# Experts whose first product comes out turned, with weights fetched tile by tile, and a gate cut in two token halves

## The edit

- Experts. The first product is computed as w1[e] transposed times z: w1 in 128-column pieces is the held operand and z the moving one, so h comes out with hidden in the partitions; 32 TensorE instructions over 128 columns stand in the place of 8 over 512. Gelu writes the operand of the second product directly. The eight transposes and the copy go.
- The first weight is no longer kept whole: each tile loads its expert's w1 (1 MB) in one transfer into one of three buffers, 39 loads in this stage instead of 16 of 0.5 MB during attention. A tile's row is loaded whole into one of eight buffers.
- Routing issues the loads of the first tile's w1 and row at its end. The layernorm weights come from those already loaded for routing.
- Gate. The 64-wide products (256 to 64, 64 to 256) are computed for two halves of 256 tokens, one in partitions 0 to 63, the other in 64 to 127. Four split buffers instead of two, and VectorE computes the low part instead of GpSimd.
- Loops with registers in the two stages are written out.

```diff
@@ -86,21 +86,22 @@
...
-        w1 = sb(top, "w1", [P, KC, E, HID])
         w2 = sb(top, "w2", [P, HID // P, E, C])
...
+        row, row_in = [sb(top, f"ex_row{i}", [P, ROW]) for i in range(8)], [sem(f"ex_row_in{i}") for i in range(8)]
+        w1, w1_in = [sb(top, f"ex_w1{i}", [P, KC, HID]) for i in range(3)], [sem(f"ex_w1_in{i}") for i in range(3)]
...
@@ -761,33 +764,35 @@
...
+    HALF = N // 2
+    EXCITES = 2 * KC
...
-    s1, th, gated = sb("gp_s1", [SE, N]), sb("gp_th", [P, KC, N]), sb("gp_gated", [P, KC, N])
+    s1, th, gated = sb("gp_s1", [P, HALF]), sb("gp_th", [P, KC, N]), sb("gp_gated", [P, KC, N])
...
-    rest = [sb(f"gp_rest{i}", [P, N]) for i in range(2)]
-    split = [sb(f"gp_split{i}", [P, 3, N], BF16) for i in range(2)]
+    rest = [sb(f"gp_rest{i}", [P, N]) for i in range(4)]
+    split = [sb(f"gp_split{i}", [P, 3, N], BF16) for i in range(4)]
...
-    p1, pA, pO = ps("gp_p1", [SE, N]), ps("gp_pA", [P, KC, N]), ps("gp_pO", [P, T, C])
+    p1, pA, pO = ps("gp_p1", [P, HALF]), ps("gp_pA", [P, KC, N]), ps("gp_pO", [P, T, C])
...
@@ -816,19 +821,19 @@
...
                 sp.dma_start(dst.rearrange("s (k p) n -> k p s n", p=P)[q % 2, :, :, bass.ds(c * N, N)],
-                             split[q % 2][:]).then_inc(s_out[q % 2], 16)
+                             split[q][:]).then_inc(s_out[q], 16)
...
@@ -860,17 +863,17 @@
...
-                if not isinstance(i, int) or i:
-                    a.wait_ge(se2, i * KC)
+                if i:
+                    a.wait_ge(se2, i * EXCITES)
                 nc.scalar.activation(s1[:], p1[:], ACT.Silu, bias=bse1[:, 0:1]).then_inc(silu1, 1)
 
             def gate_out(i):
 
-                if not isinstance(i, int) or i:
+                if i:
                     a.wait_ge(gate, i)
                 for k in range(KC):
-                    a.wait_ge(se2, i * KC + k + 1)
-                    nc.scalar.activation(th[:, k, :], pA[:, k, :], ACT.Tanh, bias=hb2[:, k:k + 1], scale=0.5).then_inc(tanhed, 1)
+                    a.wait_ge(se2, i * EXCITES + EXCITES)
+                    nc.scalar.activation(th[:, k, :].rearrange("p (h n) -> p h n", h=2), pA[:, :, k * HALF:(k + 1) * HALF], ACT.Tanh, bias=hb2[:, k:k + 1], scale=0.5).then_inc(tanhed, 1)
 
             def output(i):
...
@@ -885,12 +888,11 @@
...
             def top(c, q):
 
-                u = q % 2
                 a.wait_ge(part, c * PARTS + q + 1)
-                a.wait_ge(s_out[u], (c * 2 + q // 2) * 16)
-                a.activation(split[u][:, 0, :], pQ[q % 3][:], ACT.Copy, scale=DK ** -0.5 if q < 2 else 1.0).then_inc(hi, 1)
+                a.wait_ge(s_out[q], c * 16)
+                a.activation(split[q][:, 0, :], pQ[q % 3][:], ACT.Copy, scale=DK ** -0.5 if q < 2 else 1.0).then_inc(hi, 1)
                 a.wait_ge(left, c * 4 + q + 1)
-                a.activation(split[u][:, 1, :], rest[u][:], ACT.Copy).then_inc(midd, 1)
+                a.activation(split[q][:, 1, :], rest[q][:], ACT.Copy).then_inc(midd, 1)
 
             def values(c, q):
...
@@ -930,15 +932,19 @@
...
             def remain(c, q):
-                u = q % 2
                 dve.wait_ge(hi, c * 4 + q + 1)
-                dve.wait_ge(lo, c * 4 + max(0, q - 1))
-                v.scalar_tensor_tensor(out=rest[u][:], in0=pQ[q % 3][:], scalar=DK ** -0.5 if q < 2 else 1.0,
-                                       in1=split[u][:, 0, :], op0=ALU.mult, op1=ALU.subtract).then_inc(left, 1)
+                if c:
+                    dve.wait_ge(lo, (c - 1) * 4 + q + 1)
+                v.scalar_tensor_tensor(out=rest[q][:], in0=pQ[q % 3][:], scalar=DK ** -0.5 if q < 2 else 1.0,
+                                       in1=split[q][:, 0, :], op0=ALU.mult, op1=ALU.subtract).then_inc(left, 1)
+
+            def low(c, q):
+                dve.wait_ge(midd, c * 4 + q + 1)
+                v.tensor_tensor(split[q][:, 2, :], rest[q][:], split[q][:, 1, :], ALU.subtract).then_inc(lo, 1)
 
             def gate_sums(i):
                 dve.wait_ge(tanhed, i * KC + KC)
...
@@ -970,16 +976,23 @@
...
                     v.tensor_scalar(n1[:, t, :], y0[:, t, :], rs2[:, t:t + 1], None, ALU.mult).then_inc(n1d, 1)
                 if prev is not None:
+                    low(prev, 0)
+                    low(prev, 1)
                     remain(prev, 2)
                 if more:
                     gate_sums(i + 1)
                 if prev is not None:
                     remain(prev, 3)
+                    low(prev, 2)
+                    low(prev, 3)
 
             gate_sums(0)
             ahead(dve, chunk)
             for q in range(4):
                 remain(CHUNKS - 1, q)
+                if q:
+                    low(CHUNKS - 1, q - 1)
+            low(CHUNKS - 1, 3)
 
         @block.gpsimd
         def _(pool):
@@ -989,13 +1002,7 @@
...
-            def low(c, q):
-
-                u = q % 2
-                pool.wait_ge(midd, c * 4 + q + 1)
-                g.tensor_tensor(split[u][:, 2, :], rest[u][:], split[u][:, 1, :], ALU.subtract).then_inc(lo, 1)
-
...
@@ -1006,16 +1013,9 @@
...
                 c.link(g.tensor_tensor(rs2[:], vn[:], power[:], ALU.pow))
-                if prev is not None:
-                    for q in range(4):
-                        low(prev, q)
-
-            chunk(0, None)
-            chunk(1, 0)
-            with pool.Fori(2, CHUNKS) as i:
-                chunk(i, i - 1)
-            for q in range(4):
-                low(CHUNKS - 1, q)
+
+            for i in range(CHUNKS):
+                chunk(i)
 
         @block.tensor
...
@@ -1043,18 +1043,22 @@
...
-                if not isinstance(i, int) or i:
+                if i:
                     pe.wait_ge(silu1, i)
                 for k in range(KC):
-                    last = nc.tensor.matmul(p1[:], wse1[:, k, :], oT[:, bass.ds(i % 2, 1), k, :], start=(k == 0), stop=(k == KC - 1))
+                    for h in range(2):
+                        last = nc.tensor.matmul(p1[h * SE:(h + 1) * SE, :], wse1[:, k, :],
+                                                oT[:, bass.ds(i % 2, 1), k, h * HALF:(h + 1) * HALF], start=(k == 0), stop=(k == KC - 1))
                 last.then_inc(se1, 1)
 
             def excite(i):
                 pe.wait_ge(silu1, i + 1)
-                if not isinstance(i, int) or i >= 2:
+                if i >= 2:
                     pe.wait_ge(zd, (i - 1) * KC)
                 for k in range(KC):
-                    nc.tensor.matmul(pA[:, k, :], wse2[:, k, :], s1[:], start=True, stop=True).then_inc(se2, 1)
+                    for h in range(2):
+                        nc.tensor.matmul(pA[:, h, k * HALF:(k + 1) * HALF], wse2[h * SE:(h + 1) * SE, k, :],
+                                         s1[h * SE:(h + 1) * SE, :], start=True, stop=True).then_inc(se2, 1)
 
             def chunk(i, prev, more):
...
@@ -1210,7 +1214,6 @@
...
-                    sp.dma_start(w1[:, q, bass.ds(i, 1), :], io["L0_ffn_w1"][bass.ds(i, 1), q * P:(q + 1) * P, :].rearrange("e p n -> p e n")).then_inc(w_in, 16)
...
@@ -1502,7 +1505,15 @@
...
-            sp.wait_ge(pads_sent[0], E // 2 * 16)
+            sp.wait_ge(table, TABLE)
+            e = sp.value_load(expert[0:1, 0:1], min_val=0, max_val=E - 1)
+            sp.dma_start(w1[0][:], io["L0_ffn_w1"][bass.ds(e, 1), :, :].rearrange("e (k p) n -> p (e k) n", p=P)).then_inc(w1_in[0], 16)
+            row = sp.value_load(at[0:1, 0:1], min_val=0, max_val=E * REGION - P)
+            for i in range(CHUNKS - RING, CHUNKS):
+                sp.wait_ge(sent[i % RING], sends(i))
+            for u in range(2):
+                sp.wait_ge(pads_sent[u], E // 2 * 16)
+            sp.dma_start(first_rows[0][:], dr["routed"][bass.ds(row, P), :]).then_inc(rows_in[0], 16)
 
...
@@ -1558,9 +1569,6 @@
...
-            for i in range(CHUNKS - RING, CHUNKS):
-                pool.wait_ge(sent[i % RING], sends(i))
-
         @block.scalar
         def _(a):
             a.wait_ge(w_in, WAITS)
...
@@ -1801,51 +1809,46 @@
                     count(pp)
 
 
-def experts(nc, sem, sb, ps, io, dr, ident, w1, w2, expert, at):
+def experts(nc, sem, sb, ps, io, dr, ident, w2, weights, expert, at, row, row_in, w1, w1_in):
 
 
     HC = HID // P
-    ln_w, ln_b = sb("ex_lnw", [P, KC]), sb("ex_lnb", [P, KC])
-    RES, OUTS = 8, 4
-    z = sb("ex_z", [P, C])
-    res = sb("ex_res", [P, RES, ROW - C])
-    x, xo, st, mv, seen = sb("ex_x", [P, C]), sb("ex_out", [P, OUTS, C]), sb("ex_st", [P, 6]), sb("ex_mv", [P, 2]), sb("ex_seen", [P, 1])
+    ln_w, ln_b = weights[3:5]
+    ROWS, WBUFS, OUTS = len(row), len(w1), 4
+    xo = [sb(f"ex_out{i}", [P, C]) for i in range(OUTS)]
+    x, st, mv, seen = sb("ex_x", [P, C]), sb("ex_st", [P, 6]), sb("ex_mv", [P, 2]), sb("ex_seen", [P, 1])
     eps, power, ve, rs = (sb("ex_" + n, [P, 1]) for n in ("eps", "power", "ve", "rs"))
     zT = sb("ex_zT", [P, KC, P])
-    hs, hT = sb("ex_h", [P, HID]), sb("ex_hT", [P, HC, P])
```

(215 more changed lines are left out.)

22 lines of the change are left out of this document (11 added, 11 removed).

## What the kernel has to compute

```python
# x: [4, 1024, 256]; weights drawn as in the reference
x = layernorm(x + attn(x))              # L0_attn: wave sampling, then a gate
x = layernorm(x + ffn(x))               # L0_ffn: attention with 16 heads, then experts

def L0_attn(x, ...):                    # its end
    ...
    se = sigmoid(silu(out @ w_se1 + b_se1) @ w_se2 + b_se2)   # 256 -> 64 -> 256
    out = silu((out * se) @ w_out)
    return out

def _moe_mlp(x, gate_w, gate_b, w1, w2):                      # 4096 tokens, E = 8, HID = 1024
    logits = xf @ gate_w + gate_b
    one_hot = one_hot(argmax(logits, axis=-1), E)
    h = gelu(einsum('td,edh->teh', xf, w1), approximate=True)
    y = einsum('teh,ehd->ted', h, w2)
    out = einsum('te,ted->td', one_hot, y)
    ...
def _L0_ffn_ref(x, ...):
    x = x + _msa(_layernorm(x, ln1_w, ln1_b), w_qkv, w_proj)
    x = x + _moe_mlp(_layernorm(x, ln2_w, ln2_b), gate_w, gate_b, w1, w2)
    return x
```

## The kernel as it stood

| what | value |
|---|---|
| time, median of 3 | 1825.46 us (1822.27 to 1828.24) |
| the profiled execution: time, span | 1823.12 us, 1821.3 us |
| TensorE busy / VectorE / ScalarE / GpSimd | 1601.2 / 1256.2 / 1016.5 / 229.8 us |
| gate stage, one chunk to the next (start of L1065 at 482.11, 502.62 and 523.12 us) | 20.5 us |
| gate stage, 460 to 490 us: TensorE busy, DMA share, moved | 28.89 of 30 us, 0.70, 236 GB/s |
| routing table written (L1732) / first product of the experts (L1942) begins | 1481.72 / 1494.87 us |
| experts, 1530 to 1822 us: TensorE busy, granted clock, moved | 280.51 of 292 us, 0.99, 43 GB/s |

### Its profile

How to read it: one execution, slowest core, us unless ns; L and a number is a source line. 1 busy time by engine, 2 the same in 40 slices (tenths; PEclk the granted TensorE clock), 3 DMA queues, 4 the chain that set the end, 5 groups by cost and what they waited for, 6 DMA issues and landing times. The chain is left out here.

```text
span 1821.3 us, 31988 instructions
## 1 busy us (share of the span) xinstructions
PE 1601.2 (88%) x9378; PEld 790.4 (43%) x9379; DVE 1256.2 (69%) x2354; ACT 1016.5 (56%) x1733; POOL 229.8 (13%) x398
## 2 busy tenths in 40 slices
PE   5039989978995899999999999999997949999997
PEld 5026655644553122223323232323223826676675
DVE  4889999935552888889888888888881833333332
ACT  3179999924443277767767677777775622222121
POOL 0011111103333000000000000000000431222222
PEclk9579999989998699999999999999999969999999
DMA  3020101014564632222332222222312641111110
GB/s 98 0 80 13 46 13 45 19 53 140 201 204 171 87 75 65 71 70 74 76 77 76 64 61 66 69 76 76 76 30 87 215 158 44 49 52 48 47 52 15
DMA packets 156815, 138.32 MB, mean 76 GB/s; under 512 B 73806, under 2 KB 129807, under 8 KB 156688
## 3 DMA queue, kind: packets, MB, share of 16 engines
q1 hardware_dynamic: 150704, 122.98, 24.6%
q0 software_dynamic: 4432, 12.66, 1.9%
q10 hardware_dynamic: 1552, 1.30, 0.2%
HBM read 88.16 MB, written 49.23 MB: 75 GB/s over the span
## 5 line engine op out<-in xcount | busy, mean ns | idle before, releaser
L1272 DVE TENSOR_REDUCE at_mx<-at_pmx 128x1 f32<-128x512 f32 x1024 | 647.2, 681 | 77.7 <-PE at_pmx L1344 76.7
L1259 ACT ACTIVATE at_p<-at_pst 128x512 f32<-128x512 f32 x1024 | 539.8, 601 | 252.6 <-PE at_pst L1363 241.4
L1344 PE MATMUL at_pmx<-at_k,at_q 96*128 96x512 bf16 x1024 | 400.7, 393 | 17.5 <-DMA at_k<-scratch_ks 16.0
L1363 PE MATMUL at_pst<-at_q,at_k 99*128 99x512 bf16 x1024 | 352.2, 381 | 12.5 <-ACT at_p L1259 12.4
L1373 PE MATMUL at_pacc<-at_p,at_v 128*32 128x512 f32 x2048 | 272.7, 604 | 0.9 <-ACT at_p L1259 0.7
L1344 PEld LDWEIGHTS at_pmx<-at_k,at_q 96*128 96x128 bf16 x1024 | 99.7, 97 | 274.0 <-DVE at_mx L1272 195.5
L538 ACT ACTIVATE ws_A<-ws_steps,par_beta,par_alpha 128x672 f32<-128x672 bf16 (+2 forms) x256 | 200.6, 863 | 4.8 <-issue 4.3
L628 DVE TENSOR_TENSOR ws_AT<-ws_pA,ws_hitT 128x768 f32<-128x768 f32 (+1 forms) x192 | 180.7, 953 | 17.5 <-PE ws_pA L687 16.7
L1887 ACT ACTIVATE ex_h<-ex_pH 128x1024 f32<-128x1024 f32 x39 | 40.0, 1025 | 241.0 <-PE ex_pH L1942 241.0
L687 PE MATMUL ws_pA<-ident,ws_A 128*128 128x128 f32 x1088 | 147.2, 281 | 25.6 <-ACT ws_A L538 24.4
L1363 PEld LDWEIGHTS at_pst<-at_q,at_k 99*128 99x128 bf16 x1024 | 99.4, 98 | 159.8 <-ACT at_p L1259 97.7
(11 more groups left out here) (231 smaller groups left out, 1600.6 us busy)
## 6 DMA issues: line engine op xcount, KB each, us to landing
w<-in_L_ffn_w SPq DMA_DIRECT2D x32, 512.0 KB, 4.9
at_q<-scratch_qs SPq DMA_DIRECT2D x192, 64.0 KB, 2.9
at_k<-scratch_ks SPq DMA_DIRECT2D x192, 64.0 KB, 3.0
scratch_v<-gp_v SPq DMA_DIRECT2D x8, 1024.0 KB, 5.7
at_v<-scratch_v SPq DMA_DIRECT2D x32, 256.0 KB, 3.5
scratch_qs<-gp_split SPq DMA_DIRECT2D x16, 384.0 KB, 2.6
scratch_ks<-gp_split SPq DMA_DIRECT2D x16, 384.0 KB, 3.5
ex_res<-scratch_routed SPq DMA_DIRECT2D x39, 130.0 KB, 2.3
```

The source lines that it names most:

```text
L1259: a.activation(pt[k // 2 % 4][:, k % 2, :], pst[bank(k)][:], ACT.Exp).then_inc(exped, 1)
L1272: v.reduce_max(mx[u % 2][:, m // 2, m % 2:m % 2 + 1], pmx[bank(m)][:], AX.X).then_inc(red, 1)
L1344: nc.tensor.matmul(pmx[bank(m)][:], qst[u][0:ROWS, h, nt * P:(nt + 1) * P], kst[u][0:ROWS, h, kh * HALF:(kh + 1) * HALF], start=True, stop ...
L1363: nc.tensor.matmul(pst[bank(k)][:], kst[u][:, h, t * P:(t + 1) * P], qst[u][:, h, p * HALF:(p + 1) * HALF], start=True, stop=True).then_in ...
```

## Timing with the edit

Run time went down by 2.9%.

The kernel after the change takes 1770.56 us (median of 4, 1769.54 to 1771.83) against 1823.87 us for the kernel before, run beside it: a ratio of 0.9705, interval 0.9684 to 0.9725, 53.3 us less. The profiled spans are 1821.3 and 1770.1 us, 51.2 us apart.

What follows compares the result with a forecast made beforehand. TensorE was taken to bound the experts, and the gate once ScalarE's store wait went. Experts 30, entry and last tile 5, gate 21 and attention 1 sum to 57 us saved: 1768 us, between 1745 and 1797.

Steps and rivals of the forecast that it cites:

- The experts: Experts stage: TensorE binds, transposes go, a tile takes 7.1 to 7.3 us instead of 7.98; 39 tiles give 30 us.
- the first product in 32 short instructions: Experts' first product: over 128 columns each, it stays near 3.5 us and is 4.2 at worst.
- Loading w1 tile by tile: Experts stage: 1 MB of w1 per tile lands in 5.7 us, inside the period; three buffers should keep it hidden.
- The feared case: Experts' w1 loads run one after the other: 9.8 us a tile, 1875 us in all; chance of slower 0.05.
- The gate: Gate stage: four buffers remove ScalarE's 4.03 us store wait; chunk near 17.5 us instead of 20.5, seven chunks give 21 us.
- The halved 64-wide products: Gate: two products of 1.98 us each run as pairs in separate array halves, saving up to 1.8 us.
- TensorE's own work: Gate: once four buffers remove the store wait, TensorE's own work binds.
- the low parts on VectorE: Gate: they add some 2.5 us to VectorE, partly ahead of the gated sums, and hold the chunk near 17.5 us.
- Entry and last tile: Experts' start and end: earlier first loads, no layernorm loads and a last tile without transposes give some 5 us.
- Attention: Attention stage: it loses half its weight loads, worth 1 us.

## Review

### Why the prediction came out close, and where its terms were off

The prediction was 1768 us with 57 us saved; 1770.56 us and 53.3 us were measured. Two causes carry it: the transposes that left the experts (28.6 us of span) and the gate (20.5 us), there most of all the two further split buffers, which take away a wait of ScalarE for a store. That the sum came out so close is in part luck: in the gate two misses cancelled, and the smaller terms did not come as forecast.

**The experts (39 tiles, each with rows of one expert): right.** The prediction said that TensorE binds this stage, that the transposes go in full and that the first product in 32 short instructions costs about what it did in 8 long ones: 7.1 to 7.3 us a tile instead of 7.98, 30 us in all. Measured were 7.24 us and 28.6 us. It is shown, not only argued: with eight transposes of a constant tile added behind each second product, the tile went to 8.12 us and the span grew by 34.7 us, so each of TensorE's 0.88 us counts, and neither the written-out loops nor the rows fetched ahead made the gain. The 32 short instructions held TensorE for 3.57 us against 3.44 us of the 8 long ones in the kernel before, so 0.13 us of the tile is lost again.

**Loading w1 tile by tile: right.** A 1 MB load landed in 5.2 us in the median, inside the tile of 7.24 us, while 197 GB/s were moved; from 1490 to 1750 us TensorE waited for nothing that the trace names. The feared case, loads that follow each other at 4.9 us for each half, did not come.

**The gate: the cause was right, the forecast chunk was not, and the sum is near by luck.** The prediction named ScalarE's 4 us wait for the store of a split as what holds a chunk (from one start of the output product to the next), and put the chunk at 17.5 us after the change, for 21 us in seven chunks. From the gate's first product to attention's first reduce (the gate's stretch) the kernel got 20.5 us shorter. But the steady chunk is 18.2 us, and from the first chunk's first product to the start of the last chunk's output product only 14.4 us went: the last five of the seven distances got 2.1 to 2.6 us shorter, the second 1.5, and the first got 0.7 us longer. The other 6.1 us lie behind the last output product, for which the prediction had no term. There TensorE stood still for 6.11 us before, behind the same wait of ScalarE for a store; after the change it waits 2.18 us at that place.

The cause was the right one. Four buffers on their own, with the loops written out, took 13.1 us from the stretch, and TensorE's two waits in each chunk went: 0.59 us for a rest (what the high bf16 part of a group of q or k leaves) and 0.26 us for the gated sums. The halved 64-wide products on their own, with the loops written out too, took 4.0 us. Putting two buffers back in the new kernel cost 29 us. What the written-out loops give by themselves was not measured; they are part of the 13.1 us and of the 4.0 us alike, so their share seems small.

**TensorE's own work does not bind the gate after the change.** The prediction said that it would, and in the next breath that the low parts on VectorE would hold the chunk. Only the second is so. With four buffers, whole products and the low part on GpSimd, TensorE showed no wait at all in a chunk of 18.81 us, so there it seems to bind. The halves take 1.7 us from it but shorten the chunk by 0.94 us (0.26 us with the low part on GpSimd), because another chain, over VectorE and ScalarE, then ends last: y (the normalised sum), n (y scaled again), low parts, the rest of the third group of q and k, its middle part, tanh, gated sums. In the kernel after the two are almost level: the gated sums end at 493.59 us, and the product that reads them starts at 493.86, straight behind TensorE's transposes. What tells them apart is the kernel with the load of the sums moved ahead of three stores: TensorE's wait of 0.5 to 1.2 us in each chunk went, the chunk only went from 18.16 to 18.05 us and the time stayed (1771.57 against 1770.56 us), and TensorE now waited 0.15 us for the rest and 0.15 us for the gated sums instead.

**What the move of the low part is worth depends on the buffers.** Made by VectorE instead of GpSimd, it shortened the stretch by 2.9 us with four buffers (184.0 to 181.1), where the intervals of the two ratios overlap. With two buffers it lengthened it by 12.5 us (197.6 to 210.1), since the store then waits for VectorE to finish y and n. So the gains of the parts can't be added: 29 us lost by taking the buffers away is not what they bring to the kernel before.

**Entry and last tile: mis-sized.** From first loads issued earlier, no layernorm loads and a last tile without transposes 5 us were forecast; 1.2 us came (1.7 at the end, 0.5 lost at the entry), the largest miss of a term. The row of the first tile is issued 8.7 us after the routing table instead of 9.3, because it still waits for the padding rows; then the transposes begin 3.3 us after its issue, where they began 2.1 us after it before. The row is now fetched whole and the 1 MB of w1 is under way beside it. Which of the two makes the 1.2 us was not tried.

**Attention: nothing.** 1 us was forecast from fewer loads beside it; the stretch was 0.7 us longer. The same code took 767.7 to 771.0 us over the other runs, so neither number is clear of that spread. The same holds for the 2.3 us in front of the routing table: from the first transposes of the projection to the experts' first product the kernel before took 97.9 us, the kernel after 96.1, and the other runs with its code 95.5 to 99.8.

**How busy TensorE looked was a false lead.** In the kernel before it was busy 96% of the gate's chunk (19.66 of 20.51 us), which reads as TensorE-bound; with the same instructions and four buffers the chunk was 18.81 us. The Trainium skill says in "Perfetto Trace Analysis", section "Identifying the Most-Contended Engine", that matmul busy time is no good measure of the distance to what TensorE can do. The traces agree: the busy time of the same work fell by 0.85 us once the waits in it were gone.

### What to carry to other kernels

An engine that waits in program order also holds back what stands behind the wait; ask which product that delays, and count the stall at the end of the stage as well as the steady period. When two chains are within a microsecond of each other, relieving one gives the difference and no more: the halved products saved 1.7 us of work and returned 0.94. Moving work to a faster engine can cost if it joins the line behind something that the next store doesn't need, and more buffers may hide just that: here it cost 12.5 us with two buffers and nothing with four.

### What the runs showed of the hardware

- GpSimd's element-wise work slows VectorE's scalings: four of them, 128x256 in f32 each, took 1.37 us with GpSimd idle or on 128x4 pieces and 3.10 us with two 128x512 subtractions of GpSimd beside them. Two of these four took 1297 and 1243 ns, the other two 405 and 408. In the same kernel the four scalings of n behind them, with no subtraction beside them, took 1.13 us. The Trainium skill describes it in "SBUF — State Buffer", section "SBUF: two separate sides": the two engines share a port pair that one holds for a whole instruction while the other blocks. The trace agrees: for each subtraction (1.16 and 1.21 us) one scaling stands for about its length, and the others run at full speed.
- Two 64-wide products in different halves of the array ran side by side: 8 instructions over 256 columns held TensorE for 1.01 us, 4 over 512, as many columns in all, for 1.86 us, at a granted clock of 1.00.
- 32 f32 instructions over 128 columns, each with a weight load of its own, took 3.57 us, 0.112 us each. In the routing stage of the same kernel instructions over only 8 columns, each with such a load, also start 0.112 us apart (16 of them, here as one row). So a load and 128 columns overlap: with the load already there for every instruction, the columns cost nothing more. 8 instructions over 512 columns, the same columns with a quarter of the loads, took 3.44 us.

```profile
1398.46 1.85 PE L1794 MATMUL pg_pG<-pg_gw,pg_zT 128*128 128x8 f32 x16
```
